# A graph network kernel: node rows of the edge weight pass loaded from ScalarE's queue in place of SyncE's

## The diff under test

In pass 2 the load of node rows, and its wait for the store, leave SyncE's steps. ScalarE issues the first seven loads ahead of its steps, and then at the end of each step the load for the group seven after the one whose tanh it has just done. SyncE keeps the broadcasts, the stores of xa and the columns.

```diff
@@ SyncE, load(g, u, n) @@
-                    if p == 2 and g % 2 and not early(g, RING):
-                        sp.wait_ge(copied[u], n * 16)
...
-                    elif p in BY_TILE:
+                    elif p == 0:
                         sp.dma_start(xa[:, u, :, :], by_tile(ps["a"][cut(g, GN), :])).then_inc(xa_in[u], 16)
-                    elif ps["a"] is not None:
+                    elif p != 2 and ps["a"] is not None:
                         sp.dma_start(flat(xa, u), ps["a"][cut(g, GN), :].rearrange("(p j) d -> p (j d)", j=J)).then_inc(xa_in[u], 16)
@@ ScalarE, the edge weight pass @@
-            run_steps(act, [(5, edge_tanh), (4, gelu), (3, xdT_copy), (2, gT_copy)])
+            def load_nodes(g, u, n):
+                if not early(g, RING):
+                    act.wait_ge(xd_done.sem, xd_done.at(2, g - RING))
+                    if g % 2:
+                        act.wait_ge(copied[u], n * 16)
+                act.dma_start(xa[:, u, :, :], by_tile(x2[cut(g, GN), :])).then_inc(xa_in[u], 16)
+
+            act.wait_ge(table_ready, 2)
+            for g in range(7):
+                load_nodes(g, g % RING, g // RING)
+
+            def load_ahead(g, u, n):
+                if g + 7 < NG:
+                    load_nodes(g + 7, (g + 7) % RING, (g + 7) // RING)
+
+            run_steps(act, [(5, edge_tanh), (4, gelu), (3, xdT_copy), (2, gT_copy), (5, load_ahead)])
```

## What the kernel has to compute

```python
edge_feat = jnp.concatenate([x[row], x[col]], axis=-1)
h = jax.nn.gelu(edge_feat @ mlp_w1 + mlp_b1, approximate=False)
edge_weight = jax.nn.sigmoid(h @ mlp_w2 + mlp_b2)[:, 0]
...
deg = jax.ops.segment_sum(ew_f, col_f, num_segments=n)
dinv = jnp.where(deg > 0, jax.lax.rsqrt(deg), 0.0)
```

## The kernel as it stood

| | before |
|---|---|
| median of 3 runs | 2893.12 us (2892.75 to 2893.38) |
| the profiled execution's own time | 2918.55 us |
| its span | 2916.8 us |
| busy: TensorE matmul / VectorE / ScalarE / GpSimd | 87% / 77% / 51% / 66% |
| pass 2, first to last xdT copy | 1384.3 to 1847.1 us |
| in the stretch 1375 to 1850 us: DMA queue of SyncE, share of 16 DMA engines | 64.7% |
| in the same stretch, the gathers' queue | 13.4% |
| ScalarE idle before gelu / before the xdT copy, same stretch | 108.7 / 94.6 us |

### Profiler output for the unedited kernel

How to read it: one execution, slowest core, us unless ns; L and a number is a source line. 1 busy time by engine, 2 the same in 40 slices (tenths; PEclk the granted TensorE clock), 3 DMA queues, 4 the chain that set the end, 5 groups by cost and what they waited for, 6 DMA issues and landing times.

```text
span 2916.8 us, 64835 instructions
## 1 busy us (share of the span) xinstructions
PE 2528.7 (87%) x18991; PEld 2215.0 (76%) x18991; DVE 2248.4 (77%) x9800; ACT 1487.3 (51%) x4143; POOL 1920.5 (66%) x1950
## 2 busy tenths in 40 slices
PE   5999999877777689997998988699997888878887
PEld 5989998856666578886776666588886788778887
DVE  7999998479999868887887676588886445467776
ACT  0111011069999957776443333399995111135555
POOL 5555554169999867775754444377775777757776
PEclk9999999989999989998999898799998999999999
DMA  3333332156666479997877778677776899876775
GB/s 95 86 85 92 85 95 71 46 141 171 175 170 169 125 198 250 246 255 210 208 158 142 153 144 146 93 204 205 205 205 190 273 278 277 276 224 210 210 214 176
DMA packets 632838, 507.33 MB, mean 174 GB/s; under 512 B 152106, under 2 KB 605122, under 8 KB 632469
## 3 DMA queue, kind: packets, MB, share of 16 engines
q1 hardware_dynamic: 468380, 314.03, 39.9%
q0 software_dynamic: 48192, 98.93, 16.0%
q10 hardware_dynamic: 115897, 89.98, 9.4%
HBM read 308.85 MB, written 193.82 MB: 172 GB/s over the span
## 4 chain that ended last, share of the span: by engine, by line
DMA 15%; PE 12%; ACT 11%; SPq 9%; issue 8%; POOL 8%; DVE 3%; POOLq 0%; DVEq 0%; ACTq 0%
DMA xh<-hx 8%; POOL G L832 8%; ACT o L893 5%; ACT r L958 4%; SPq L663 3%; SPq L650 3%; DMA G<-h,rec_tab 2%; PE bank L1464 2%; DMA G<-x,rec_tab 2%; SPq L654 2%; DMA dst_bc<-dst_row 2%; ACT yT L910 2%; PE bank L1552 1%; PE bank L1531 1%; PE bank L1479 1%
## 5 line engine op out<-in xcount | busy, mean ns | idle before, releaser
L832 POOL DMA_INDIRECT G<-x,rec_tab x786 | 752.3, 957 | 402.8 <-issue 200.7
L1404 PE MATMUL bank<-w_rel,xm 128*128 128x128 f32 x3920 | 493.9, 282 | 0.0
L1464 PE MATMUL bank<-G,S 128*128 128x128 f32 x3144 | 486.5, 278 | 0.0
L1404 PEld LDWEIGHTS bank<-w_rel,xm 128*128 128x128 f32 x3920 | 456.3, 193 | 13.2
L1464 PEld LDWEIGHTS bank<-G,S 128*128 128x128 f32 x3144 | 421.7, 195 | 0.0
L893 ACT ACTIVATE o<-r,nbb,rsb 128x128 f32<-128x128 f32 x786 | 329.9, 483 | 36.5 <-DMA x2w<-o 21.3
L832 POOL DMA_INDIRECT G<-x2w,rec_tab x262 | 256.1, 978 | 128.7 <-issue 76.8
L832 POOL DMA_INDIRECT G<-h,rec_tab x262 | 247.8, 946 | 96.4 <-issue 65.9
L1030 DVE SCALAR_TENSOR_TENSOR xm<-typ_bc,bank 128x512 f32<-128x512 bf16 x490 | 296.4, 669 | 0.0
L743 POOL DMA_INDIRECT gat<-in_x_dram,src_c x196 | 213.0, 1087 | 112.3 <-PE bank L1392 50.7
L851 ACT ACTIVATE msum<-bank 128x512 f32<-128x512 f32 x49 | 29.3, 597 | 490.9 <-PE bank L1404 490.9
(11 more groups left out here) (197 smaller groups left out, 5946.7 us busy)
## 6 DMA issues: line engine op xcount, KB each, us to landing
xa<-x SPq DMA_DIRECT2D x524, 192.0 KB
x<-o SPq DMA_DIRECT2D x262, 192.0 KB
x<-o ACTq DMA_DIRECT2D x131, 192.0 KB
h<-o ACTq DMA_DIRECT2D x131, 192.0 KB
xh<-hx SPq DMA_DIRECT2D x131, 192.0 KB, 4.1
xa<-xh SPq DMA_DIRECT2D x131, 192.0 KB
xa<-in_x_dram SPq DMA_DIRECT2D x130, 192.0 KB
out_dram<-o ACTq DMA_DIRECT2D x130, 192.0 KB
```

The costliest lines, as they stand in the source:

```text
L832: pool.indirect_dma_start(G[:, u, k, 0:W if p == 4 else D], None, ps["gather"], bass.IndirectOffsetOnAxis(ap=rec_tab[:, g, k, 0:1], axis=0 ...
L1404: ins = nc.tensor.matmul(to, xm[:, b % 2, r_, c * MC:(c + 1) * MC], w_rel[:, r_ * D:(r_ + 1) * D], start=False, stop=(r_ == R - 1))
L1464: ins = nc.tensor.matmul(bj(u % 4)[:, j, :], tile_S(u, k)[:, j, :], G[:, u, k, 0:D], start=False, stop=(k == K - 1))
```

## A guess before measuring

The prediction took SyncE's queue to bound the edge weight pass, costing at most 71 us; 60% of that, 43 us, was taken as gain, with little cost on ScalarE, giving 2,850 us, range 2,812 to 2,890.

## Timing with the edit

The kernel now needs 1.7% less time.

The changed kernel takes 2,840.72 us (median of 4 runs, 2,838.47 to 2,842.66) against 2,893.14 us of the kernel before beside it: a ratio of 0.9828, with a 95% interval of 0.9812 to 0.9844, or 52.4 us less. The profiled execution of the changed kernel took 2,838.47 us.

The account below looks back on a forecast made before the run.

Parts of the forecast that it names:

- SyncE's queue bounds the pass: Edge weight pass: SyncE's issues of stores, broadcasts and node loads (16.9%, 16.6%, 10.4%) and broadcast flight (10.3%) bound it, not arithmetic.
- At most 0.55 us a group, 71 us, down to TensorE's 3.01 us: Edge weight pass: 3.56 us a group against 3.01 us between destination matmuls when nothing is late; the most the queue costs.
- 60% of that, 43 us: Edge weight pass: share of the 71 us expected as gain, since stores stay on SyncE and bytes share the DMA engines.
- ScalarE's issue delays the tanh by some 0.2 us: ScalarE's step after the gT copy: a 0.43 us issue in a 0.27 us gap delays the tanh, costing little.
- The wait for the store: SyncE's steps in the edge weight pass: wait in front of the node load, removed with it so broadcasts issue earlier; unsized separately.
- The way to the other side: ScalarE's issues held 1.7 us each or waiting for a store, TensorE waiting: 0.3 us more a group, 2,933 us; slower 0.15.

## Looking back

### Why the prediction was right

The kernel got faster by 52.4 us, to 2,840.7 us; 2,850 us was forecast, within 2,812 to 2,890.

The main cause is that SyncE, held by what already stood in its DMA queue, could not issue the broadcasts of destinations in time, and the node loads were part of what stood there. In the edge weight pass of the profiled execution before, issues held SyncE for 372 of 463 us, VectorE waited 86.3 us for broadcasts, and TensorE stood idle behind it for 33 us and ran its matmuls at a mean granted clock of 0.91. With the loads on ScalarE's queue, VectorE's wait is 9.8 us, TensorE is busy for 391.86 of 392 us at a clock of 1.00, and the pass ends where TensorE's own sequence ends. Two other ways of relieving the same queue gave the same time without moving the loads: loading only a third of the node rows, still from SyncE (2,841.9 us, 0.9815 of the time before), and moving only the column stores, in pieces of 4 bytes, to ScalarE (2,845.4 us, 0.9817), which took 0.2 of 56 MB off the queue. In both the pass took the same time as after the change, to within 2.1 us.

- *SyncE's queue bounds the pass.* Right. Its issues and the flight of broadcasts were 54% of the chain of waits in front; after, they are gone and 98% of the chain is TensorE's.
- *At most 0.55 us a group, 71 us, down to TensorE's 3.01 us.* The floor was right: 391.9 us over 130 steps is 3.01 us a group. As a gain in the median, 71 us was too much: it was read from an execution that took 2,918.6 us where the median is 2,893.1. Traced a second time the unchanged kernel had a pass of 454.0 us, not 462.8; for the median it is about 445 us by estimate.
- *60% of that, 43 us, because the stores stay and are the longest issues.* This is the term that was mis-sized. The gap closed entirely: 70.9 us between the two traces, about 53 us by the estimate for the median. The stores were not long of themselves: their median hold fell from 1,725 to 386 ns once the loads had left the queue ahead of them. The share was too small and the gap it was taken from too large, and the two errors partly cancelled; that the forecast came within 10 us is in part luck.
- *ScalarE's issue delays the tanh by some 0.2 us.* Wrong, and harmless. The issue runs in ScalarE's sequencer while the copy before it executes (both start at 1606.21 us in the timeline below), and the tanh waits 0.27 us for TensorE, as before.
- *The wait for the store was counted as part of what the change removes.* It had no share. With that wait put back alone, the changed kernel took 2,845.2 us, 0.9819 of the time before.
- *The way to the other side: ScalarE held by its issues, and TensorE waiting for its copies.* It didn't happen here (the loads held ScalarE's sequencer for 367 ns in the median), but it is real. With 50,304 more 4-byte packets on ScalarE's queue its tanh waited 66.5 us for issues, broadcasts were late as well (40.6 us), 11 us more went by behind the pass, and together that took the whole gain (2,885.8 us, 0.9988).

Two stretches of the changed kernel's timeline show the tanh and the issue:

```profile
1603.14 0.43 ACTq L951 DMA_DIRECT2D xa<-x  x1
...
1603.20 0.38 ACT L931 ACTIVATE gT<-bank 128x256 f32<-128x256 f32 x1
...
1603.85 0.26 ACT L944 ACTIVATE th<-bank,mb2h 128x2 f32<-128x2 f32 x1 [0.27 <-PE bank L1581]
...
1606.21 0.37 ACTq L951 DMA_DIRECT2D xa<-x  x1
1606.21 0.38 ACT L931 ACTIVATE gT<-bank 128x256 f32<-128x256 f32 x1
```

The Trainium skill, "DMA: Bandwidth & Descriptors", section "Issuing engines are not separate DMA queues", says that transfers from all engines share the same 16 DMA engines, and that issuing from several saves only the sequencer's time to issue, usually small beside the transfer itself. That the queues share something agrees with the run with more packets on ScalarE's queue: SyncE's issues held it for 292 us, against 226 us without them. But the sequencer's time was not small here: 372 of 463 us, and spreading the issues was worth 52 us.

What stays open is what inside the DMA system fills up. In the three traces in which SyncE's queue bound the pass (the unchanged kernel twice, and the changed kernel with a second set of column stores on SyncE), it moved 334 to 343 packets a us (packets over the stretch of the pass, for instance 159,632 in 475 us); in the traces that reached TensorE's floor it moved at most 313 (126,272 in 404 us, a third of the rows). This fits a limit in packets on one queue. But a second set of column stores on ScalarE's queue made broadcasts late while SyncE's queue moved 249 packets a us (107,311 in 431 us), so something across the queues holds issues up as well, and no run here separates the two.

### What to carry to other kernels

When the chain of waits runs through one queue's issues, what counts is everything in that queue, and a store that holds the issuing engine for 1.7 us may only be standing behind something else. Count packets beside bytes: here it was enough to move the 4-byte columns, 0.3% of the bytes. Take a bound from a trace only after comparing that execution's own time with the median, and add to an engine's idle time what its clock loses to the pauses (38 us here, on 33 us of idling).

### What the runs showed of the hardware that was not expected

- A packet of 4 bytes took far less DMA engine time than one of 512: on ScalarE's queue 40,560 column packets took 6.2% of 16 engines over 406 us, 9.9 ns each, and 51,384 packets of node loads took 24.4% over 403 us, 30.6 ns each. Yet moving the cheap ones off SyncE's queue gave the same gain. The engine time of the packets does not explain the delay: broadcasts were on time with SyncE's queue at 60.5% of the 16 engines (columns moved to ScalarE), and late with it at 46.5% (the changed kernel with a second set of columns on SyncE).
- The DMA engines' mean share rose from 0.79 to 0.83 with the same transfers in less time, so 0.79 was not the most that they could do.
- Three different reliefs of very different size (loads moved, loads cut to a third, columns moved) end within 3 us of the same pass: 391.9, 391.9 and 394.0 us. TensorE, busy from end to end, is the next bound.
